# Moving four gating products per batch from VectorE to GpSimd in a state-space scan and mixture-of-experts layer

**Profile.** One profiled execution on the slowest core, in us unless ns is written; L12 is line 12 of the kernel. 1 busy time (PEld: TensorE's weight loads), 2 busy tenths in 40 slices (PEclk: granted clock), 3 DMA queues, 4 the chain that ended last, 5 costly groups with the idle time before them and its releaser, 6 DMA issues.

```text
span 695.6 us, 8634 instructions
## 1 busy us (share of the span) xinstructions
PE 548.6 (79%) x2318; PEld 375.9 (54%) x2318; DVE 448.5 (64%) x674; ACT 260.0 (37%) x435; POOL 359.7 (52%) x311
## 2 busy tenths in 40 slices
PE   5376765786888695978878779969999999999920
PEld 1122222254556253645545468848888888888710
DVE  0598997889976989987899968463333333333314
ACT  3536536542425542413434523242232232232203
POOL 0065874863872954875637834313455545554323
PEclk9997658698998898998989999979999999999975
DMA  3561140050000280050001080252333333333245
GB/s 98 128 242 45 25 97 0 32 121 0 2 1 0 80 262 21 1 121 32 31 0 62 1 263 11 57 163 39 55 55 48 54 54 49 56 50 51 35 91 173
DMA packets 37341, 47.07 MB, mean 68 GB/s; under 512 B 14976, under 2 KB 28480, under 8 KB 36128
## 3 DMA queue, kind: packets, MB, share of 16 engines
q1 hardware_dynamic: 28784, 36.26, 18.4%
q0 software_dynamic: 8512, 10.26, 9.3%
HBM read 26.42 MB, written 11.83 MB: 55 GB/s over the span
## 4 chain that ended last, share of the span: by engine, by line
PE 46%; DVE 25%; issue 12%; DMA 6%; ACT 4%; POOL 3%; SPq 1%; DVEq 0%; POOLq 0%; ACTq 0%
PE bank L578 15%; DVE h L826 14%; PE bank L598 9%; PE bank L520 4%; PE bank L450 4%; PE bank L509 3%; DVE bx L818 3%; PE bank L459 3%; PE bank L588 2%; DMA acc_rows<-ob,lst 2%; DVE act L929 1%; DMA slot_list<-ent,pos 1%; PE bank L430 1%; PE bank L561 1%; PE bank L437 1%
## 5 line engine op out<-in xcount | busy, mean ns | idle before, releaser
L1159 POOL TENSOR_TENSOR hc<-h,bc 128x512 f32<-128x512 f32 x128 | 170.1, 1333 | 156.5 <-DVE h L826 153.3
L826 DVE TENSOR_TENSOR_SCAN h<-bank,bx 128x512 f32<-128x512 f32 x128 | 155.0, 1212 | 4.2 <-ACT bank L717 4.2
L717 ACT ACTIVATE bank<-bank,aneg 128x512 f32<-128x512 f32 x128 | 84.5, 663 | 188.6 <-PE bank L450 187.6
L578 PE MATMUL bank<-w,xbT 128*128 x468 | 120.8, 408 | 1.8 <-DVE xbT L1056 0.9
L818 DVE TENSOR_TENSOR bx<-bank,bc 128x512 f32<-128x512 f32 x128 | 87.7, 687 | 39.5 <-PE bank L450 33.6
L450 PE MATMUL bank<-hl_delta,sel 128*128 128x512 f32 x128 | 70.1, 547 | 47.7 <-DVE h L826 47.7
L578 PEld LDWEIGHTS bank<-w,xbT 128*128 128x128 f32 x468 | 87.5, 194 | 20.1 <-issue 2.4
L1185 POOL DMA_INDIRECT acc_rows<-ob,lst x39 | 61.7, 1581 | 67.4 <-ACT ob L771 44.0
L450 PEld LDWEIGHTS bank<-hl_delta,sel 128*128 128x128 f32 x128 | 28.1, 219 | 93.6 <-DVE h L826 83.5
L1064 DVE TENSOR_TENSOR ab<-bank,sg 128x512 f32<-128x512 f32 x39 | 26.9, 691 | 76.7 <-PE bank L578 71.4
L598 PE MATMUL bank<-w,aT 128*128 x312 | 73.8, 379 | 1.7 <-DVE aT L1070 1.7
(11 more groups left out here) (146 smaller groups left out, 693.3 us busy)
## 6 DMA issues: line engine op xcount, KB each, us to landing
w<-in_w SPq DMA_DIRECT2D x6, 1024.0 KB, 8.4
w_raw<-in_w SPq DMA_DIRECT2D x8, 512.0 KB, 6.0
xT<-in_xT SPq DMA_DIRECT2D x4, 512.0 KB, 4.9
wg_raw<-in_wgu SPq DMA_DIRECT2D x1, 2048.0 KB, 10.2
w<-in_w SPq DMA_DIRECT2D x1, 2048.0 KB, 12.9
fin<-acc_rows SPq DMA_DIRECT2D x4, 512.0 KB, 5.5
out<-fin_o SPq DMA_DIRECT2D x4, 512.0 KB, 3.0
hl_delta<-hi_delta SPq DMA_DIRECT2D x6, 256.0 KB, 3.7
```

What stands on the lines that cost most here:

```text
L578: mm = nc.tensor.matmul(dst[i % 2][:, :], xbT[:, i % 2, x, k, :], w1_flat[:, ds(base + ((w * DT + k) * 2 + half) * INTER, INTER)], start=( ...
L717: act_(da[n % 2][:, :], da[n % 2][:, :], ACT.Exp, scale=aneg[:, n:n + 1]).then_inc(decay_ready, 1)
L826: nc.vector.tensor_tensor_scan(out=h[:, n % 4, :], data0=da[n % 2][:, :], data1=bx[:, n % 2, :], initial=0.0, op0=ALU.mult, op1=ALU.add).t ...
L1159: po.tensor_tensor(out=hc[:, n % 8, :], in0=h[:, n % 4, :], in1=bc[:, b % 2, 1, :], op=ALU.mult).then_inc(hc_ready, 1)
```

**Old kernel.**

- median of 3 runs: 696.06 us (695.73 to 699.7)
- profiled execution: 697.41 us, span 695.6 us
- VectorE busy: 448.5 us (64%)
- GpSimd busy: 359.7 us (52%)
- TensorE busy: 548.6 us (79%)
- `hc` on GpSimd (L1159): x128, mean 1333 ns
- scan `h` on VectorE (L826): x128, mean 1212 ns
- scatters of slots on GpSimd (L1144): x32, mean 1110 ns

**Reference program.**

```python
def attn(x, A_log, D, W_x, W_dt, b_dt):          # x: 4 x 512 x 256, state 16
    xp = einsum('bld,pd->blp', x, W_x)
    delta_p, B, C = xp[..., :64], xp[..., 64:80], xp[..., 80:]
    delta = softplus(delta_p @ W_dt.T + b_dt)
    # per channel d and state n, over time t:
    # h[t] = exp(delta[t] * A) * h[t-1] + delta[t] * B[t] * x[t];  y[t] = sum_n h[t] * C[t]
    return y + x * D

def ffn(x, router_w, w1, w2, w_gate, w_up, w_down):   # 8 experts, the best 2 of each token
    logits = x @ router_w                             # top-2, softmax over the two
    routed = sum(score * (silu(g) * u) @ w2[e])       # g, u = split(x @ w1[e])
    shared = (silu(x @ w_gate) * (x @ w_up)) @ w_down # shared expert, 1024 wide
    return routed + shared

x = layernorm(x + attn(x)); x = layernorm(x + ffn(x))
```

**Patch.** For batches 0 to 2 the odd slices' second products leave VectorE's `u` step and become `g1`, `g3`, `g5`, `g7` in GpSimd's table; scatters 1, 4, 5 and 7 are moved by one group. The last batch's products are as before.

```diff
-POOL_AT = {5: ["turn0", "turn1"], 10: ["lo0"], 12: ["lo1"], 17: ["g0"], 21: ["g2"], 22: ["scatter0"],
-           23: ["scatter1"], 24: ["scatter2"], 25: ["g4"], 26: ["scatter3"], 27: ["scatter4"], 28: ["scatter5"],
-           29: ["g6"], 30: ["scatter6"], 31: ["scatter7"]}
+POOL_AT = {5: ["turn0", "turn1"], 10: ["lo0"], 12: ["lo1"], 17: ["g0"], 19: ["g1"], 21: ["g2"], 22: ["scatter0"],
+           23: ["g3"], 24: ["scatter1", "scatter2"], 25: ["g4"], 26: ["scatter3"], 27: ["g5"],
+           28: ["scatter4", "scatter5"], 29: ["g6"], 30: ["scatter6", "scatter7"], 31: ["g7"]}
...
                     drained_by(nc.vector.scalar_tensor_tensor(out=act[:, i, :], in0=th[:, i % 2, :], scalar=1.0,
                                                               in1=w[:, :], op0=ALU.add, op1=ALU.mult), m, name)
-                    if i % 2 and m < LAST:
-                        gate(m, i)
```

**Effect.** The edit cost 2.9% of the run time.

The changed kernel took 715.91 us (715.14 to 723.18, 4 runs), the kernel before 696.42 us (695.73 to 699.7, 4 runs): 19.5 us more, a ratio of 1.0294 with a 95% interval of 1.0253 to 1.0335. The direction was forecast, the size was not: 10.5 us were expected, with an upper bound of 712.

The account below looks back on a forecast made before the run. VectorE was taken to lead the scan stage, with GpSimd's queue holding TensorE at batch ends: 304.2 to 304.9 against 300.99. Three batches, each 3.2 to 3.9 us later, made about 10.5 us, so 706.5 us, range 699 to 712.

Parts of the forecast that it names:

- That slice 7's product ends a batch and that GpSimd reaches it late: At each of three batch ends TensorE stops at down0.1 for GpSimd's last step behind group 31: 3.2 to 3.9 us later.
- That two products off VectorE let `hc` of group 23 start 1.5 to 2.2 us earlier: Ahead of GpSimd's group 23, products of 1.42 and 0.76 us leave VectorE: up to 2.2 us gained, perhaps only 1.5.
- That GpSimd needs 21 steps of 1.24 us, 26.0 us, from group 23 to the last product: GpSimd's queue of nine hc, five second products and seven scatters: 26.0 us from 280.41, reaching 306.4 before the gain.
- the restart: TensorE going on after its stop at a batch end; the prediction gave this no term.
- The way to a faster kernel, VectorE's 7.6 us a batch coming off the chain once GpSimd's queue holds nobody up: Should TensorE's release not hang on GpSimd's queue, 7.6 us per batch go: about 673 us; over 1% faster, chance 0.07.
- the moved scatters: In GpSimd's queue from group 23 on, seven scatters counted as steps of about 1.24 us each, with no separate term.

**Why the prediction was right in direction and too small.**

**Main cause.** A batch is scanned in 32 groups. GpSimd works in order, and the change put the second product (`act * gh`) of slice 7, the last slice, behind group 31, at the end of a queue that from group 23 on holds nine products with C (`hc`), five second products and seven scatters. TensorE, in order too, stops at a piece of the down projection until that product is done, and only then spreads the next batch's first group. These stops were 5.47, 4.89 and 6.27 us at the three batch ends, about 1.1 us before. With slice 7's product alone given back to VectorE the kernel took 700.1 us in place of 715.9. With all products on GpSimd but no scatter in front of them (and the last eight left out) it took 697.7, a ratio of 1.0022 (0.9996 to 1.0048) to the kernel before.

**That slice 7's product ends a batch and that GpSimd reaches it late: right.** This carried the direction.

**That two products off VectorE let `hc` of group 23 start 1.5 to 2.2 us earlier: right.** Between group 2 and group 23 the scans gained 1.64, 1.75 and 1.83 us in the three batches, 5.2 in all.

**That GpSimd needs 21 steps of 1.24 us, 26.0 us, from group 23 to the last product: mis-sized.** A step cost what was said, but the queue was taken as never waiting. It took 26.4, 28.0 and 27.2 us; before, it was 20.5 to the last product each time. In the third batch GpSimd waited 1.83 us for a scan behind TensorE, some of whose matmuls just before took 0.63 us in place of 0.39, and in the fourth one scatter took 1.81 us in place of 1.0. The queue thus cost 20.0 us in three batches, where 16.2 had been counted (3 x (26.0 - 20.6)): 3.8 us too few.

**Left out: the restart, put at nothing.** The sum let TensorE resume at its old pace. At the end of the second batch, after standing 5.47 us, it ran at a granted clock of 0.50, and eight matmuls of the next pieces took 3.23 us in place of 1.89. From the end of the last product to group 2 of the next batch the delay grew by 2.4 and 1.65 us, and behind the fourth batch by 0.65 up to the last sum of y: 4.7 us.

The sum by the two traces is then 20.0 + 4.7 - 5.2 = 19.5 us, where 10.5 had been forecast; of the 9.0 us missing, the queue makes 3.8 and the restart 4.7. That the sum equals the difference of the medians is chance: the changed kernel entered the stage 2.0 us earlier in its trace, which leaves 17.5 of the spans' difference of 17.8.

**The way to a faster kernel, VectorE's 7.6 us a batch coming off the chain once GpSimd's queue holds nobody up: not seen.** With the scatters out of the queue the time was only that of before. TensorE still stood 2.2 to 4.2 us for the last product there, so a kernel in which nobody waits for GpSimd was not run. In a kernel with all products on GpSimd and the scatters moved into the next batch, VectorE's next step waited 2.71 us for TensorE and the scans came no sooner. In these kernels a product of 2.7 us less on a busy engine was not 2.7 us less of the kernel.

**Not seen at all: the moved scatters.** The prediction counted them as steps of the queue and no more. Moved alone, with all products where they had been, they cost 7.1 us (703.0 against 695.9): the products still on VectorE got longer beside GpSimd's (3.38 us in place of 2.7), and two scatters stood ahead of `hc` of group 31. The products moved alone cost 9.4 us (705.1 against 695.7). Why that is 10.9 us less than the whole change is open in part: in the two traces the queue was 5.6 us shorter, and these executions lay 4.2 us apart.

**What to carry to other kernels.**

When work moves to an engine that is half idle, count its queue from the last moment it was waiting up to the step that others wait for, in order, with DMA issues in it: a mean load of 52% says nothing of the end of a batch. Add to a longer wait of TensorE what it loses after the wait, and read that from rows where it had stood as long. Take small side work such as scatters out of the stretch in front of the awaited step, but look at what their transfers will run beside.

**What the runs showed of the hardware.**

A VectorE product of two operands in SBUF does not share time with GpSimd's products; it waits for them. It took 0.68 us with GpSimd idle, 2.69 us beside two of GpSimd's steps, 3.38 beside three, and 4.35 where it began just ahead of three; beside such runs of steps it ended 0.56 us after the last. GpSimd's next product got in ahead of it, and only an indirect DMA or a pause let it through. So the scatters between GpSimd's products were gaps for VectorE, and moving them lengthened products that nobody had touched. The Trainium skill (SBUF — State Buffer, section "SBUF: two separate sides") states that the two engines share a port pair, held by one for a whole instruction. The traces agree that one waits, and show that the wait can last for two or three of GpSimd's instructions.

Eight scatters of 128 entries of 8 bytes, issued within 10 us, stretched a store of 512 KB beside them from 2.9 to 10.2 us; with these scatters left out it took 2.9 us.
